# Cross attention in a five-block Perceiver kernel: the context products of tile t-1 move in front of the scores of tile t

## The diff under test

`weighted(t - 1)` is issued ahead of `scores(t)` and of the second `maximum()` of the tile, where it was issued behind both. Nothing else differs: the same instructions, waits and buffers.

```diff
                     if t + 1 < CT:
                         values_keys1(b, t + 1)
                     maximum()
+                    if t >= 1:
+                        weighted(t - 1)
                     scores(t)
                     maximum()
-                    if t >= 1:
-                        weighted(t - 1)
                     if t in KEYS_AFTER:
                         keys(b + 1, KEYS_AFTER[t])
                 keys(b + 1, 2)
```

## The program it belongs to

```python
Q = query @ Wq.T + bq; K = key_value @ Wk.T + bk; V = key_value @ Wv.T + bv   # 16 heads of 16
scores = einsum('bhsd,bhtd->bhst', Q, K) / 4
ctx = einsum('bhst,bhtd->bhsd', softmax(scores), V)                            # layer 0
...
k, v = split(kv @ Wkv.T); k = where(k > 0, k + 1, exp(k))                      # layer 1, same context
kv_summary = einsum('bhsd,bhse->bhde', k, v)
```

## Baseline

| | |
|---|---|
| time, median of 3 runs | 2445.38 us (2441.59 to 2450.39) |
| profiled execution, its own time | 2436.05 us |
| its span | 2434.3 us |
| TensorE busy (matmuls) | 2074.1 us, 85% |
| VectorE, GpSimd, ScalarE busy | 1259.5, 859.0, 784.3 us |
| chain that ended last, by engine | PE 70%, DVE 10%, issue 6%, ACT 6%, POOL 4%, DMA 3% |
| mean granted clock of TensorE | 0.875 |

### One profiled run, no edit

The page is one execution under the profiler, slowest core; times in us unless marked ns, Lnnn a source line. Parts: engine busy times, 40 slices in busy tenths (PEclk is TensorE's granted clock), DMA queues, the critical chain, the costliest instruction groups (busy, mean ns, idle before and its releaser), DMA issues.

```text
span 2434.3 us, 36228 instructions
## 1 busy us (share of the span) xinstructions
PE 2074.1 (85%) x12502; PEld 1454.9 (60%) x12502; DVE 1259.5 (52%) x2306; ACT 784.3 (32%) x1387; POOL 859.0 (35%) x590
## 2 busy tenths in 40 slices
PE   5999999999999999999999997579769999980760
PEld 3666767776777767677776774254454665450650
DVE  5566556566566656656656655771363442460013
ACT  3445444444544544444444451121012110210120
POOL 2444544544644544454364351420100000007016
PEclk9899999989988998999899897789887877785775
DMA  6011011011111101101101001000200000021754
GB/s 231 19 36 54 27 44 37 27 44 37 36 36 37 54 27 36 45 27 44 37 27 44 19 0 63 1 1 1 87 1 0 1 1 0 1 78 66 219 168 106
DMA packets 51386, 110.53 MB, mean 45 GB/s; under 512 B 9463, under 2 KB 24412, under 8 KB 50702
## 3 DMA queue, kind: packets, MB, share of 16 engines
q1 hardware_dynamic: 42382, 95.38, 12.0%
q0 software_dynamic: 4608, 10.37, 1.6%
q10 hardware_dynamic: 4352, 4.20, 0.5%
HBM read 96.42 MB, written 15.73 MB: 46 GB/s over the span
## 4 chain that ended last, share of the span: by engine, by line
PE 70%; DVE 10%; issue 6%; ACT 6%; POOL 4%; DMA 3%; ACTq 0%; DVEq 0%; POOLq 0%; SPq 0%
PE psum L628 8%; PE psum L605 7%; PE psum L516 6%; PE psum L518 5%; PE psum L517 5%; PE psum L477 5%; PE psum L556 5%; PE psum L622 4%; PE psum L600 4%; ACT keys_parts L1041 3%; PE psum L920 3%; PE psum L899 2%; DVE arena L1335 2%; PE psum L984 2%; DVE keys_parts L1368 2%
## 5 line engine op out<-in xcount | busy, mean ns | idle before, releaser
L1852 POOL TENSOR_TENSOR arena<-arena 128x1024 f32<-128x1024 f32 (+1 forms) x176 | 425.6, 2418 | 285.7 <-ACT arena L1090 285.7
L1335 DVE TENSOR_REDUCE arena<-psum 128x1 f32<-128x512 f32 x408 | 268.5, 685 | 76.4 <-PE psum L556 67.5
L1090 ACT ACTIVATE arena<-psum 128x512 f32<-128x512 f32 (+1 forms) x416 | 243.3, 596 | 200.9 <-PE psum L605 138.7
L605 PE MATMUL psum<-q_hi,keys_parts 128*128 128x256 f32 (+1 forms) x832 | 292.1, 374 | 0.0
L1078 ACT ACTIVATE arena<-arena 128x256 f32<-128x256 f32 (+1 forms) x209 | 87.3, 418 | 535.9 <-DVE arena L1382 535.9
L556 PE MATMUL psum<-keys_parts,q_max 128*128 128x512 f32 (+1 forms) x544 | 218.2, 457 | 38.0 <-DVE arena L1335 34.6
L1368 DVE TENSOR_TENSOR keys_parts<-arena,keys_parts 64x512 fp32r<-64x512 f32 (+1 forms) x272 | 180.8, 665 | 119.5 <-ACT keys_parts L1041 116.4
L628 PE MATMUL psum<-arena 128*128 128x256 f32 (+1 forms) x832 | 235.2, 405 | 0.0
L516 PE MATMUL psum<-w_hi,ctx_hi 128*128 128x512 f32 (+1 forms) x418 | 207.1, 496 | 10.6 <-ACT keys_parts L1041 9.4
L1773 POOL TENSOR_TENSOR rstd<-vareps,minus_half 128x8 f32<-128x8 f32 x6 | 9.9, 1648 | 579.1 <-DVE vareps L1262 579.1
L605 PE MATMUL psum<-q_lo,keys_parts 128*128 128x256 f32 (+1 forms) x832 | 213.9, 280 | 0.0
(11 more groups left out here) (261 smaller groups left out, 3510.5 us busy)
## 6 DMA issues: line engine op xcount, KB each, us to landing
arena<-in_ctxT SPq DMA_DIRECT2D x48, 512.0 KB, 4.4
arena<-in_ctx SPq DMA_DIRECT2D x48, 512.0 KB, 3.6
arena<-in_w_gu SPq DMA_DIRECT2D x16, 768.0 KB, 8.4
arena<-in_w_dn SPq DMA_DIRECT2D x16, 384.0 KB, 7.3
gx_slots<-zeros SPq DMA_DIRECT2D x1, 4096.0 KB
arena<-gx_slots SPq DMA_DIRECT2D x16, 256.0 KB, 5.5
eo_slots<-arena ACTq DMA_DIRECT2D x16, 256.0 KB, 7.2
arena<-in_w_q SPq DMA_DIRECT2D x1, 2048.0 KB, 8.2
```

The costliest lines, as they stand in the source:

```text
L605: mm = nc.tensor.matmul(sbank[0:n, c, g * 4 * S:(g + 1) * 4 * S], keys_parts[:, 2 * c + g, t * P:t * P + n], part[:, 2 * c + g].rearrange( ...
L1090: nc.scalar.activation(PT[t % 2][0:n, c], sbank[0:n, c], ACT.Exp).then_inc(s["exp_done"], 1)
L1335: ins = nc.vector.tensor_reduce(maxq[:, u:u + 1, q], mbank[u % 2][:, 0:n], AX, ALU.max)
L1852: nc.gpsimd.tensor_tensor(accP[0:n], accP[0:n], PT[t % 2][0:n], ALU.add).then_inc(s["acc_done"], 1)
```

## A guess before measuring

TensorE was taken to bound the main loop. 2445 + 21 (batch starts) + 12 (key chunks) = 2478 us; with some vanishing in waits at the batch's end, the forecast was 2474 us, between 2450 and 2497.

## Timing with the edit

Run time went up by 0.96%.

With the context products in front of the scores the kernel takes 2466.74 us (median of 5, 2466.25 to 2481.11) against 2445.38 (median of 5, 2440.73 to 2450.39). By the medians it is slower by 21 us. The ratio is 1.0096, 95% interval [1.0065, 1.0127], which is 23 us, between 16 and 31. The kernel before was run again with the experiments, with medians of 2440.22 us (20 runs) and 2436.37 us (17 runs); against these the change would cost 27 to 30 us.

What follows compares the result with a forecast made beforehand.

Steps and rivals of the forecast that it cites:

- The stand at a batch's start: First context product, ahead of tile 1's scores, waits some 1.5 us for VectorE; 0.2 comes back: 1.3 us x 16 = 21 us.
- The key chunks: Chunks in tiles 8 and 12: VectorE reduces the second maximum before their input; 0.4 us lost each, 0.8 x 16 = 12 us.
- the steady tiles: Tiles in mid-batch: TensorE's matmuls follow with hardly a gap, exponentials still hide behind the next tile's values; no cost in the sum.
- the discount: At the batch's end: some of the loss should vanish in waits there, so 2474 us was forecast instead of 2478.
- the sum of 33: Whole kernel: 21 us for the batch starts and 12 us for the key chunks, added to 2445 us.

## Afterwards

### Why the prediction was right in the main, and what it left out

The forecast was 2474 us, slower by 29 us, and the kernel takes 2466.7 us against 2445.4, slower by 21 us, or 16 to 31 us by the interval of the ratio. The main cause is the one named: the first context product of a batch now stands 1.4 us for VectorE, 21.0 us in the whole trace.

**The stand at a batch's start is the main cause, and it was sized right.** The prediction said that the first context product, moved ahead of the scores of tile 1, would reach TensorE about 1.5 us before VectorE has freed the PSUM bank that it adds up in, that 0.2 us would come back, and that 1.3 us in 16 batches cost 21 us. The trace shows a new wait of 21.0 us in 15 batches on VectorE's last step on the old result. Moving the product in tile 1 alone, with all else as before, gave 1.0101 [1.0072, 1.0130], which cannot be told from the whole change (1.0096 [1.0065, 1.0127]). In its trace the stretch from a batch's first product to its last, which now holds the scores of tile 1, grew by 1.3 us (65.27 against 63.95), and the rest of the batch, where the wait took their place, is as long as before (23.50 against 23.48 us on the mean); the whole change adds 1.9 to 2.2 us to batches of equal granted clock. Replacing the reciprocal in VectorE's chain (1.75 us) by a multiplication of 0.4 us removed the wait with the order left as changed. The Trainium skill's page "Trainium Architecture — The Big Picture" (Inside one NeuronCore) says that each engine has its own instruction stream and meets the others only through semaphores; the trace agrees, with TensorE idle for 1.56 us in one such wait while scores that were ready stood one place further back.

**The key chunks cost what was said in sum, but not where.** These are the matmuls that make the keys of the next batch; their input, the context split into a high and a low part, ends on VectorE. The prediction took 0.4 us each for the chunks in tiles 8 and 12, because VectorE would reduce a second row maximum before it turns to that input. (Its 0.8 us in 16 batches are 12.8 us and went into the sum as 12.) With tile 1 alone put back to the old order, 0.80 us per batch stays. By the spacing of the context products it is about 0.6 at the end of the batch, 0.1 in tile 8 and 0.2 in tile 4, which the prediction did not name, less 0.1 that the steady tiles gain (4.87 against 4.90 us). At the end of the batch the mechanism is the one that was named: VectorE stands 2.26 us for the scores of the maximum while the copy-out behind it could run. The size there was too small, in tile 8 too large, and tile 4 was left out; that the sum agrees is luck. In tile 4 this is the chain of the changed kernel:

```profile
719.97 2.37 POOL L1852 TENSOR_TENSOR arena<-arena 128x1024 f32<-128x1024 f32 x1
720.55 2.87 DVE L1310 TENSOR_TENSOR ctx_lo<-arena,ctx_hi 128x1024 fp32r<-128x1024 f32 x1 [0.42 <-ACT ctx_hi L1027]
...
723.56 0.50 PE L516 MATMUL psum<-ctx_hi,w_hi 128*128 128x512 f32 x1 [0.50 <-DVE ctx_lo L1310]
```

and this of before:

```profile
703.77 2.41 POOL L1852 TENSOR_TENSOR arena<-arena 128x1024 f32<-128x1024 f32 x1
...
705.39 1.87 DVE L1310 TENSOR_TENSOR ctx_lo<-arena,ctx_hi 128x1024 fp32r<-128x1024 f32 x1 [0.43 <-ACT ctx_hi L1027]
```

The context split ends 1.08 us behind GpSimd's sum in both (723.42 against 722.34, 707.26 against 706.18). It starts earlier under the sum now, so its record is longer. The same holds for all 48 splits of this size in the loop of the changed kernel: each ends 1.08 or 1.09 us behind a GpSimd operation that was running when it started, while one ahead of the loop that meets none takes 1.2 us. In turn a 128x256 operation of GpSimd that starts under a split takes 1.7 us instead of 0.7 and ends 0.59 us behind it. The Trainium skill's page "SBUF — State Buffer" (SBUF: two separate sides) calls the port pair that VectorE and GpSimd share an exclusive lock, which also holds between a VectorE operation with two SBUF inputs and a GpSimd operation that reads SBUF; these rows agree with it. No run took GpSimd's sum away, so the share of tile 4 is read from the trace and not tested.

A second chain is longer: the exponential of the second-layer keys queues on ScalarE behind those of the scores. VectorE's waits for it, before and then after:

```profile
DVE arena L1387 <- ACT arena L1078: 51.8, 207, 1.1
```

```profile
DVE arena L1387 <- ACT arena L1078: 117.5, 209, 1.7
```

In the steady tiles this costs nothing, as they take 4.87 us where they took 4.90; whether it costs something elsewhere is not tested.

**The reason for the discount did not hold.** The prediction took 4 us off the sum of 33 because some of the loss should vanish in waits at the batch's end. TensorE's waits there on the row maxima are 35.7 us, 34.6 before: nothing was absorbed. The loops of the two profiled executions differ by 31 us, near the sum of 33, though the one after is the longest execution of its kernel. The interval of 16 to 31 us holds the 29 and not the 33: that the discount brought the forecast nearer is luck.

**What was left out is the clock, so that parts do not add up in time.** The sum took each microsecond of waiting as one of time. The end of a batch, from the product of tile 12 to the next batch's first, takes 22.7 us in the kernel before where the trace grants a mean clock of 0.85, and 24.0 us at 0.72. How many ends fall to the low one moved with small changes of a batch's length: 7 of 15 before, 10 with two matmuls added to each batch of that kernel, 14 with four. With the four, 0.9 us per batch or 14 us in all, which would be 1.0055, the kernel took 1.0103 [1.0071, 1.0135] times as long; in its trace the ends add 5 us to the 14, and some 10 us lie behind the loop, where the kernels are alike and single traces differ by up to 15 us. So too with tile 1 alone put back to the old order: 0.80 us of batch stayed, but all 15 ends at the low clock, 0.5 us longer on the mean, and the ratio went only from 1.0096 [1.0065, 1.0127] to 1.0077 [1.0054, 1.0100]. In the changed kernel itself 7 of 15 ends have the low clock, as before, and its ends are as long on the mean (23.51 against 23.48 us), so this explains little of its own loss; it explains why undoing parts gives back less than they cost. The mean of an end mixes two levels: in these ends matmuls of 512 columns follow one another by either 0.43 or 0.23 us, and from 936.20 to 949.80 us of the kernel before the granted clock was 0.50, with 1.00 on both sides. The Trainium skill's page "TensorE: Matmul & The Clock Gate" (Part 1: The HAM clock gate) names 1.2 and 2.4 GHz as the clock's two levels; the trace agrees, with these two shares. The parts of the 21 us measured cannot be told apart better than the interval of 16 to 31 us.

### What to carry to other kernels

In an in-order queue on the engine that bounds the loop, a block moved forward brings its waits forward with it: look for the tile where its input is freed just in time (here the first of each batch, where the bank came free 0.3 us ahead of the product), not at the steady tiles, where nothing changed by more than 0.03 us. If a move is wanted for all tiles, the first after a hand-over can keep its old place; here that took the wait away, but the kernel stayed at 1.0077 [1.0054, 1.0100] of the time before. Where the granted clock falls in a part of each batch, compare stretches at the same granted clock before attributing a few tenths of a per cent to an edit.

### What was unexpected of the hardware

Different kernels settle at the same batch length, though their batches are made up differently. With tile 1 alone put back to the old order, with the short reciprocal and with four matmuls added to the kernel before, batch after batch took 88.7 us, with the end at a mean granted clock of 0.70 to 0.72; from a batch's first product to its last they take 64.75, 66.04 and 64.84 us, and their ends 24.0, 22.7 and 23.9 us. The kernel with the new order in six of the twelve tiles, neither the first nor those at the key chunks, joined them for its last six batches, with 64.18 and 24.55 us. With two matmuls added, batches of 88.4 us alternate with shorter ones, and in the kernel before they run from 86.64 to 87.99 us. A pad of 0.43 us gave 1.0045 [1.0023, 1.0068] and one of 0.85 us 1.0103 [1.0071, 1.0135]. Why 88.7 us is where they settle stays open.
